# A graph and mixture-of-experts layer on one core: front rebuilt, node work behind the row reads, one-hot matrix by one VectorE comparison

## Chip, cores and metric

One Trainium2 chip, of which the kernel uses one core of eight. The metric is device time in microseconds (us) of one execution, the median of several. TensorE's two clock levels are 1.2 and 2.4 GHz.

## What is computed

3125 nodes with 256 features each and 50,000 edges sorted by destination (`dst`), all in fp32. Cut to what matters:

```python
xn = layernorm(x)
# graph attention, 8 heads of 32; loops are added to the edges
g = layernorm(xn) * ln1_g + ln1_b
h = g @ W
a_src, a_dst = per-head sums of h * att_src, of h * att_dst
e = leaky_relu(a_src[src] + a_dst[dst], 0.2)
ee = exp(e - segment_max(e, dst)[dst])
agg = segment_sum(h[src] * ee, dst) / segment_sum(ee, dst)
o = layernorm(agg + g @ W_res + bias) * ln2_g + ln2_b
graph = o + gelu_tanh(o @ w1 + b1) @ w2 + b2
# linear attention, 4 heads of 32, 4 memory keys and values
q, k, v = split(rmsnorm(xn) @ w_qkv)
context = softmax_over_nodes(k) @ v
mix = rmsnorm((softmax_over_features(q) @ context) @ w_out + b_out) + xn
x = x + graph + mix
# routed experts: top 2 of 8, 256 -> 1024 -> 256 with exact gelu
x = x + moe(layernorm(x))
```

## The kernel before

Nodes lie on the 128 partitions, in 25 tiles (the last one partly filled). The program runs its stages one after the other; each is a block with one written instruction stream for each engine, tied by counting semaphores (`then_inc`, `wait_ge`). `after(engine, sem, n)` waits until the semaphore has n counts, and nothing when n is not positive.

- `setup_and_nodes` (L165): loads, the layer norms, for each tile the normalised rows (`an`, `bn`), their transposes (L613, L618), the products with `W` and `W_res` (L625, 512 columns), with `w_qkv` (L632, L635, L638), the addition of the bias to the residual (L409), the products with the attention vectors (GpSimd, `shares` L309), then the query softmax (L484 and after) and the key softmax with its context. The edge list (L255) is loaded by SP's queue. It leaves `node_am` (the 8 shares of each node and its upper bound of the maximum), the row table in DRAM (`table`, 264 columns: h and the source shares), `agg`, `res`, and the list of work items.
- `exact_maxima` (L695) only works where the bound is far from the true maximum.
- `graph_items` (L805): the edges in 98 groups of 512 (`EG`, four of 128, `JG`). A group touches one or a few tiles of destinations; each pair of group and tile is an item, 122 in all. For a group GpSimd issues four indirect row reads (L861) into one of four slots of `rows`, and SP one broadcast of the destinations `dst_all` (L867). For item i, in the order of the chain:
  - `select_t` (VectorE, L900) compares the destinations with the node number on the partition: one-hot, nodes x edges;
  - `shares` (TensorE, L1001): `ps_am` = one-hot x `node_am`, the destination's shares for each edge;
  - logits (VectorE, four small operations, L923 to L931);
  - the exponential (ScalarE, `weights`, L974, L975);
  - `weigh` (VectorE, L905): rows x weight;
  - `select` (ScalarE, L961): the other one-hot `sel`, edges x nodes, by four absolute differences (L965) and one Relu(1 - d) (L969);
  - `sums` (TensorE, L1011): `ps_sum` = `sel` x `wx`, four products of 264 columns, which the profile counts as eight;
  - `add` (VectorE, L913): into `agg`.
  
  `sel`, `sel_t`, `wx`, `z`, `ps_am` and `ps_sum` have three slots each (`RING`). The steps are software-pipelined: step i of VectorE does the logits of item i, the weighing of i-1, the addition of i-2 and `select_t` of i+2; ScalarE does the exponentials of i and `select` of i+2, which waits until the sums of i-1 have read the slot; TensorE does the sums of i-1 and the shares of i+2.
- `nodes_finish` (L1227): divides `agg` by the weight sums, adds the residual (L1343, L1345), the second layer norm, the mix output with its norm (`query` L1269, `mix` L1285), and then the feed-forward for each tile by `feed_forward` (L1033), in bf16 with a high and a low part of each operand (L1150 makes the low part of the hidden values).
- `route` (L1397), `experts` (L1715) and the output are the same before and after.

## Time and profile before

| what | value |
|---|---|
| time, median of 3 runs | 1441.47 us (1438.17 to 1443.1) |
| the profiled execution's own time | 1438.89 us |
| its span in the profile | 1437.1 us |
| TensorE products / weight loads, busy | 1074.6 / 918.4 us |
| VectorE busy | 920.0 us |
| ScalarE busy | 654.9 us |
| GpSimd busy | 642.9 us |
| mean granted clock of TensorE | 0.871 |

How to read it: PE is TensorE, PEld its weight load, DVE VectorE, ACT ScalarE, POOL GpSimd, SP the engine whose queue issues most DMAs; an engine with a q is its sequencer or queue. L905 is line 905 of the kernel. A granted clock of 1.0 is 2.4 GHz and one of 0.5 is 1.2 GHz; a mean between them is a share of time at each. The busy times overlap, so none of them is the span; which engine sets the pace differs from stage to stage.

### The profile page before, as it was taken

The numbers are of one execution on the slowest core, as the hardware profiler recorded it, in microseconds if no ns is written. First come the engines' busy times: TensorE is split into PE (matmuls) and PEld (weight loads), VectorE is DVE, ScalarE is ACT, GpSimd is POOL, SyncE is SP. The second block draws the span as 40 slices with busy tenths as digits, with TensorE's granted clock in tenths as the row PEclk, the third lists the DMA queues.
The fourth block names the chain that finished last, engine by engine and source line by source line (L and its number), as shares of the span: only waits on it lengthen the run. The fifth ranks groups of instructions, "written<-read, shape, count | busy, mean of one in ns | idle before, by whom it ended". The sixth has DMA issues, their size and how long they took to land. (4 is left out here: it accounts for less than half of the span.)

```text
span 1437.1 us, 31797 instructions
## 1 busy us (share of the span) xinstructions
PE 1074.6 (75%) x7882; PEld 918.4 (64%) x7883; DVE 920.0 (64%) x2023; ACT 654.9 (46%) x1785; POOL 642.9 (45%) x675
## 2 busy tenths in 40 slices
PE   0299648888787878777758999541199999999960
PEld 0177436676676766666537999531089898988960
DVE  2899855676676666666788887389344544444425
ACT  0044344556465555555475666241364454454420
POOL 1088337777777777777540000041523333343220
PEclk9999767899899888899879999555599999999995
DMA  4000325555555555555400000542511111111117
GB/s 146 22 1 0 95 68 152 159 159 162 158 158 158 159 152 156 158 156 161 138 0 2 0 0 0 185 146 78 209 42 44 49 53 44 45 54 48 37 49 252
DMA packets 76754, 138.41 MB, mean 96 GB/s; under 512 B 14392, under 2 KB 44804, under 8 KB 76584
## 3 DMA queue, kind: packets, MB, share of 16 engines
q0 software_dynamic: 24960, 69.80, 17.7%
q1 hardware_dynamic: 48242, 64.94, 14.2%
q10 hardware_dynamic: 3510, 3.20, 0.7%
q8 instruction: 16, 0.26, 0.1%
q14 instruction: 26, 0.21, 0.0%
HBM read 119.31 MB, written 18.58 MB: 96 GB/s over the span
## 5 line engine op out<-in xcount | busy, mean ns | idle before, releaser
L861 POOL DMA_INDIRECT rows<-table,src_i x392 | 377.2, 962 | 160.0 <-issue 114.9
L1011 PE MATMUL ps_sum<-wx,sel 128*128 128x264 f32 x976 | 291.6, 450 | 67.3 <-DVE wx L905 66.9
L1011 PEld LDWEIGHTS ps_sum<-wx,sel 128*128 128x128 f32 x976 | 202.0, 217 | 110.0 <-issue 47.1
L965 ACT ACTIVATE sel<-iota_n,dst_e 128x128 f32 (+1 forms) x488 | 155.9, 390 | 217.2 <-PE ps_sum L1011 203.9
L1001 PEld LDWEIGHTS ps_am<-node_am,sel_t 128*128 128x128 f32 x976 | 140.8, 211 | 63.1 <-issue 46.5
L1121 ACT ACTIVATE e_hf<-e_ps_h,e_b 128x256 f32<-128x256 f32 x256 | 100.1, 473 | 170.4 <-PE e_ps_h L1075 170.4
L1085 PE MATMUL e_ps_y<-w,e_hh 128*128 x1024 | 169.4, 273 | 0.0
L1001 PE MATMUL ps_am<-node_am,sel_t 128*128 (+1 forms) x976 | 132.6, 269 | 42.8 <-DVE sel_t L900 42.8
L1075 PE MATMUL e_ps_h<-e_xh,w 128*128 128x256 bf16 x1024 | 160.3, 274 | 0.5 <-ACT e_hf L1121 0.5
L905 DVE TENSOR_TENSOR wx<-rows,ps_w 128x1024 f32<-128x1024 f32 x122 | 149.0, 1221 | 14.0 <-ACT ps_w L974 7.7
L1768 POOL DMA_INDIRECT slots<-e_y,slot_i x64 | 63.5, 992 | 211.2 <-DVE e_y L1804 201.4
L1150 DVE TENSOR_TENSOR e_hl<-e_hf,e_hh 128x1024 bf16<-128x1024 f32 x64 | 78.4, 1225 | 115.0 <-ACT e_hh L1126 115.0
L1085 PE MATMUL e_ps_y<-w,e_hl 128*128 x512 | 139.6, 273 | 0.0
L900 DVE TENSOR_SCALAR sel_t<-dst_all,node_id 128x512 f32 (+1 forms) x122 | 62.1, 509 | 99.9 <-SPq L872 89.4
L1075 PEld LDWEIGHTS e_ps_h<-e_xh,w 128*128 x1024 | 100.8, 98 | 12.9 <-issue 1.0
L1085 PEld LDWEIGHTS e_ps_y<-w,e_hh 128*128 128x128 bf16 x1024 | 100.2, 98 | 11.6
L1075 PE MATMUL e_ps_h<-e_xl,w 128*128 128x256 bf16 x512 | 98.5, 274 | 0.0
L969 ACT ACTIVATE sel<-sel,ones 128x512 f32<-128x512 f32 x122 | 88.1, 722 | 4.0
L1121 ACT ACTIVATE g_hf<-g_ps_h,fb 128x128 f32<-128x128 f32 x200 | 56.8, 366 | 54.1 <-PE g_ps_h L1075 54.1
L1761 POOL DMA_INDIRECT e_xin<-tokens,token_i x64 | 63.5, 992 | 27.2 <-issue 18.3
L1504 POOL TENSOR_TENSOR w<-r_raw,w 128x2048 bf16<-128x2048 f32 x8 | 37.8, 4720 | 80.2 <-ACT w L1522 80.2
L1491 POOL IOTA tile_no<- 128x128 f32 x1 | 0.2, 236 | 158.3 <-issue 158.3
(332 smaller groups left out, 2095.2 us busy)
## 6 DMA issues: line engine op xcount, KB each, us to landing
dst_all<-dst_f SPq DMA_DIRECT2D x98, 256.0 KB, 3.5
r_raw<-in_L_ffn_W_dram SPq DMA_DIRECT2D x16, 1024.0 KB, 7.5
rows<-table,src_i POOLq DMA_INDIRECT x392
table<-agg SPq DMA_DIRECT2D x1, 3300.0 KB, 11.5
tokens<-r_scratch SPq DMA_DIRECT2D x25, 128.0 KB, 1.8
acc<-in_x_dram SPq DMA_DIRECT2D x2, 1536.0 KB, 6.9
out_dram<-acc ACTq DMA_DIRECT2D x24, 128.0 KB
got<-slots SPq DMA_DIRECT2D x2, 1280.0 KB, 15.5
```

Of the source, the lines that this page charges most:

```text
L861: nc.gpsimd.indirect_dma_start(rows[:, slot, j, :], None, k.table, bass.IndirectOffsetOnAxis(ap=k.src_i[:, j, g:g + 1], axis=0)).then_inc( ...
L905: nc.vector.tensor_tensor(wx[:, s, :, 0:D].rearrange("p j (h d) -> p j h d", h=GH), rows[:, slot, :, 0:D].rearrange("p j (h d) -> p j h d" ...
L965: m = nc.scalar.activation(sel[:, s, j, :], k.iota_n[:, bass.ds(b * P, P)], ACT.Abs, scale=-1.0, bias=k.dst_e[:, j, bass.ds(g, 1)])
L969: nc.scalar.activation(sel[:, s], sel[:, s], ACT.Relu, scale=-1.0, bias=k.ones[:, 0:1]).then_inc(s_sel, 1)
L1001: m = nc.tensor.matmul(ps_am[s][:, j, :], sel_t[:, s, j * P:(j + 1) * P], k.node_am[:, b, :], start=True, stop=True)
L1011: m = nc.tensor.matmul(ps_sum[s][:], sel[:, s, j, :], wx[:, s, j, :], start=(j == 0), stop=(j == JG - 1))
L1075: m = nc.tensor.matmul(ps_h[q][:, b - q * half, :], w1[:, kt, b, :], xx[:, par, kt, :], start=(c == 0), stop=(c == len(steps) - 1))
L1085: m = nc.tensor.matmul(f.ps_y[par][:, v, :], hx[:, par, b, v * P:(v + 1) * P], w2[:, b, :], start=(c == 0), stop=(c == len(steps) - 1))
L1121: m = nc.scalar.activation(hf[:, q, b, :], ps_h[q][:, b, :], gelu, bias=bias[:, q * half + b:q * half + b + 1])
L1150: nc.vector.tensor_tensor(hl[:, par, q * half:(q + 1) * half], hf[:, q], hh[:, par, q * half:(q + 1) * half], ALU.subtract).then_inc(s_h, 1)
L1761: nc.gpsimd.indirect_dma_start(xin[:, i % 2, w, :], None, k.tokens, bass.IndirectOffsetOnAxis(ap=k.token_i[:, n:n + 1], axis=0)).then_inc( ...
L1768: nc.gpsimd.indirect_dma_start(k.slots, bass.IndirectOffsetOnAxis(ap=k.slot_i[:, n:n + 1], axis=0), y[:, i % 2, w, :], None).then_inc(s_st ...
```

## The change

- **Front.** x is loaded and normalised in five chunks of five tiles. One transpose of the normalised rows feeds both branches: ScalarE scales the transposed tile by `ln1_g` and `ln1_b` while it copies it out (`gained`), and a tile has one product of 272 columns (256 of `W` and 16 that hold `W` times the attention vectors, made once by GpSimd, `s_prods`). The per-tile products with the attention vectors on GpSimd and the comparisons that count edges below a tile on VectorE (L413) are gone. ScalarE's queue loads the edge list and the weights.
- **Node work behind the row reads.** The products with `W_res` and `w_qkv`, the addition of the bias, the query and key softmax, the context, the mix output and its statistics, and the base rows are put between the items of `graph_items` (`behind` on each engine, for the node of every second item at first).
- **Item loop.** `sel` is made by one VectorE comparison of 128 x 512 with two inputs behind `select_t`; ScalarE's five operations leave. The logits have three operations in place of four. The shares take `node_am` in three bf16 parts (`am`), 12 products in place of 4 in fp32. `ps_sum` has two slots in place of three. The list of items is unrolled, with one step written for each.
- **Finish.** The division and the residual are done for seven tiles first, and for the other 18 by GpSimd while the feed-forward runs (`rows`, `base`), as are the low parts of its two weights; the norm's multiplication and addition are fused.
- The rest of the program stays.

```diff
-                nc.gpsimd.tensor_tensor(prod[:, par, 0, :], k.agg[:, i, 0:D], att[:, 0, :], ALU.mult)
-                nc.gpsimd.tensor_tensor(prod[:, par, 1, :], k.agg[:, i, 0:D], att[:, 1, :], ALU.mult).then_inc(s_prod, 1)
...
-                nc.vector.tensor_scalar(edge_less[0:GROUPS, :], edge_f[0:GROUPS, 1, :], k.iota_n[0:GROUPS, bass.ds(i * P, 1)],
-                                        0.0, ALU.is_lt, ALU.add, accum_out=below[0:GROUPS, bass.ds(i, 1)]).then_inc(s_less, 1)
...
+            pool.wait_ge(s_w, 16 * 3)
+            for n in range(2):
+                nc.gpsimd.tensor_tensor(prod[:, n], w_h[:, :, 0:D], att[:, n:n + 1, :].to_broadcast([P, KT, D]),
+                                        ALU.mult).then_inc(s_prods, 1)
...
+            for n, v in enumerate((a.src, a.dst)):
+                act.dma_start(edge_i[0:GFULL, n, :], v[0:GFULL * EG].rearrange("(g e) -> g e", e=EG)).then_inc(s_edge, 16)
+                act.dma_start(edge_i[GFULL:GROUPS, n, 0:GREST],
+                              v[GFULL * EG:E].rearrange("(g e) -> g e", g=1)).then_inc(s_edge, 16)
...
+            def gained(t):
+                act.wait_ge(s_turned, t + 1)
+                for kt in range(KT):
+                    m = nc.scalar.activation(k.side[:, t, kt * P:(kt + 1) * P], ps_t[t % 2][:, kt, :], ACT.Identity,
+                                             scale=g1c[:, 0, kt:kt + 1], bias=g1c[:, 1, kt:kt + 1])
+                m.then_inc(s_side, 1)
...
+            def kept(t):
+                act.wait_ge(s_h, t + 1)
+                nc.scalar.copy(k.agg[:, t, :], ps_h[t % 2][:, 0:ROW])
+                nc.scalar.copy(k.node_am[:, t, 0:GH], ps_h[t % 2][:, ROW:ROW + GH]).then_inc(s_evac, 1)
...
-        sel_t = sb("sel_t", [P, RING, EG])
+        sel_t = sb("sel_t", [P, RING, EG], BF16)
...
-        z = sb("z", [P, RING, 4, JG, GH])
+        z = sb("z", [P, RING, 3, JG, GH])
+        am = sb("am", [P, TILES, 3, 2 * GH], BF16)
...
-        ps_sum = [own.enter_context(nc.psum_tensor(f"ps_sum{i}", [P, ROW], F32)) for i in range(RING)]
+        ps_sum = [ps(f"ps_sum{i}", [P, ROW]) for i in range(2)]
...
+            def select(i):
+                b, g = place(i)
+                after(dve, s_sum, i - 2)
+                nc.vector.tensor_tensor(sel[:, i % RING], k.iota_n[:, bass.ds(b * P, P)].unsqueeze(1).to_broadcast([P, JG, P]),
+                                        k.dst_e[:, :, bass.ds(g, 1)].to_broadcast([P, JG, P]), ALU.is_equal).then_inc(s_sel, 1)
...
-                                               op1=ALU.max).then_inc(s_link, 1)
-                dve.wait_ge(s_link, i * 3 + 2)
-                nc.vector.tensor_tensor(zz[:, 2], zz[:, 1], ps_am[s][:, :, GH:2 * GH], ALU.subtract).then_inc(s_link, 1)
-                dve.wait_ge(s_link, i * 3 + 3)
-                nc.vector.tensor_scalar(zz[:, 3], zz[:, 2], 0.0, None, ALU.min).then_inc(s_z, 1)
+                nc.vector.scalar_tensor_tensor(out=z[:, s, 1], in0=z[:, s, 0], scalar=SLOPE, in1=z[:, s, 0], op0=ALU.mult,
+                                               op1=ALU.max).then_inc(s_link, 1)
+                dve.wait_ge(s_link, i * 2 + 2)
+                nc.vector.scalar_tensor_tensor(out=z[:, s, 2], in0=z[:, s, 1], scalar=k.cap[:, 0:1], in1=am_of(s)[:, :, GH:2 * GH],
+                                               op0=ALU.subtract, op1=ALU.subtract).then_inc(s_z, 1)
...
+            def residual(t):
+                dve.wait_ge(s_prod, t + 1)
+                nc.vector.tensor_tensor(k.side[:, t, :], ps_x[2][:, 0:D], k.gbias[:], ALU.add).then_inc(s_res, 1)
...
+                if 0 <= c < CHUNKS and n == 1:
+                    link(nc.vector.tensor_reduce(qtop[:], heads(c), AX_X, ALU.max))
+                    nc.vector.tensor_tensor(heads(c), heads(c), over_d(qtop[:]), ALU.subtract).then_inc(s_q0, 1)
+                if 0 <= c < CHUNKS and n == 3:
+                    dve.wait_ge(s_q1, c + 1)
+                    link(nc.vector.tensor_reduce(qtop[:], heads(c), AX_X, ALU.add))
+                    link(nc.vector.reciprocal(qtop[:], qtop[:]))
+                    nc.vector.tensor_tensor(heads(c), heads(c), over_d(qtop[:]), ALU.mult).then_inc(s_q2, 1)
...
+            def step(i):
+                logits(i)
+                if i >= 1:
+                    weigh(i - 1)
+                if i >= 2:
+                    add(i - 2)
+                if i + 2 < ITEMS:
+                    select_t(i + 2)
+                    select(i + 2)
...
+            link(nc.vector.tensor_copy(am[:, :, 0, :], k.node_am[:]))
+            link(nc.vector.tensor_tensor(am_rest[:], k.node_am[:], am[:, :, 0, :], ALU.subtract))
+            link(nc.vector.tensor_copy(am[:, :, 1, :], am_rest[:]))
+            link(nc.vector.tensor_tensor(am_rest[:], am_rest[:], am[:, :, 1, :], ALU.subtract))
+            nc.vector.tensor_copy(am[:, :, 2, :], am_rest[:]).then_inc(s_split, 1)
...
-            def select(i, s, g, b):
-                after(act, s_sum, i - 2)
-                for j in range(JG):
-                    m = nc.scalar.activation(sel[:, s, j, :], k.iota_n[:, bass.ds(b * P, P)], ACT.Abs, scale=-1.0,
-                                             bias=k.dst_e[:, j, bass.ds(g, 1)])
-                m.then_inc(s_abs, 1)
-                act.wait_ge(s_abs, i + 1)
-                nc.scalar.activation(sel[:, s], sel[:, s], ACT.Relu, scale=-1.0, bias=k.ones[:, 0:1]).then_inc(s_sel, 1)
...
+            def based(t):
+                nc.scalar.activation(k.acc[:, t, :], k.acc[:, t, :], ACT.Identity, scale=k.x_scale[:, t:t + 1],
+                                     bias=k.x_shift[:, t:t + 1])
...
-                for j in range(JG):
-                    m = nc.tensor.matmul(ps_am[s][:, j, :], sel_t[:, s, j * P:(j + 1) * P], k.node_am[:, b, :], start=True,
-                                         stop=True)
-                m.then_inc(s_am, 1)
+                for j in range(JG):
+                    for n in range(3):
+                        m = nc.tensor.matmul(am_of(s)[:, j, :], sel_t[:, s, j * P:(j + 1) * P], am[:, b, n, :], start=(n == 0),
+                                             stop=(n == 2))
+                m.then_inc(s_am, 1)
...
+            def products(t):
+                pe.wait_ge(s_bn_t, t + 1)
+                after(pe, s_qkv, t)
+                after(pe, s_res, t)
+                for to, what in ((0, 0), (MC, 2 * MC)):
+                    for kt in range(KT):
+                        nc.tensor.matmul(ps_x[1][:, to:to + MC], bn_t[:, kt, :], k.w_qkv[:, kt, what:what + MC], start=(kt == 0),
+                                         stop=(kt == KT - 1))
+                for kt in range(KT):
+                    nc.tensor.matmul(ps_x[1][:, D:D + MC], k.w_qkv[:, kt, MC:2 * MC], bn_t[:, kt, :], start=(kt == 0),
+                                     stop=(kt == KT - 1))
+                for kt in range(KT):
+                    m = nc.tensor.matmul(ps_x[2][:, 0:D], k.side[:, t, kt * P:(kt + 1) * P], k.w_res[:, kt, :], start=(kt == 0),
+                                         stop=(kt == KT - 1))
...
-            for t0, t1 in ((0, 13), (13, TILES)):
-                hv = k.agg[:, t0:t1, 0:D].rearrange("p t (h d) -> p t h d", h=GH)
-                link(nc.vector.tensor_tensor(hv, hv, rden[:, t0:t1, :].unsqueeze(3).to_broadcast([P, t1 - t0, GH, GHD]),
-                                             ALU.mult))
-            link(nc.vector.tensor_tensor(k.agg[:, :, 0:D], k.agg[:, :, 0:D], k.res[:], ALU.add))
-            row_stats(nc, dve, link, t, k.agg, 1)
...
+        batches = ((0, 7), (7, 16), (16, TILES))
+        spreads_at = (0, 6, 13)
...
+            def base(i):
+                nc.gpsimd.tensor_tensor(k.acc[:, i, :], k.acc[:, i, :], k.fb2[:], ALU.add)
+                nc.gpsimd.tensor_tensor(k.qv[:, i, :], k.qv[:, i, :], k.gout[:], ALU.mult).then_inc(s_base, 1)
+            def rows(i):
+                n = i - batches[0][1]
+                nc.gpsimd.tensor_tensor(by_head(i, i + 1), by_head(i, i + 1), over_d(i, i + 1), ALU.mult).then_inc(s_over, 1)
+                pool.wait_ge(s_over, n + 1)
+                nc.gpsimd.tensor_tensor(k.agg[:, i, 0:D], k.agg[:, i, 0:D], k.side[:, i, :], ALU.add).then_inc(s_rows, 1)
...
-                link(nc.vector.tensor_tensor(k.agg[:, i, 0:D], k.agg[:, i, 0:D], k.g2[:], ALU.mult))
-                nc.vector.tensor_tensor(xin[:, par, 0, :], k.agg[:, i, 0:D], k.b2n[:], ALU.add).then_inc(s_xin, 1)
-                link(nc.vector.scalar_tensor_tensor(out=k.xn0[:, i, :], in0=k.xn0[:, i, :], scalar=norm[:, bass.ds(i, 1)],
-                                                    in1=k.gout[:], op0=ALU.mult, op1=ALU.mult))
-                link(nc.vector.tensor_tensor(k.acc[:, i, :], k.acc[:, i, :], k.xn0[:, i, :], ALU.add))
-                dve.wait_ge(s_xin, i + 1)
-                nc.vector.tensor_tensor(k.acc[:, i, :], k.acc[:, i, :], xin[:, par, 0, :], ALU.add).then_inc(s_acc, 1)
...
+                link(nc.vector.scalar_tensor_tensor(out=xin[:, par, 0, :], in0=k.agg[:, i, 0:D], scalar=mean[:, i:i + 1],
+                                                    in1=k.g2[:], op0=ALU.subtract, op1=ALU.mult))
+                nc.vector.scalar_tensor_tensor(out=xin[:, par, 0, :], in0=xin[:, par, 0, :], scalar=rstd[:, i:i + 1],
+                                               in1=k.b2n[:], op0=ALU.mult, op1=ALU.add).then_inc(s_xin, 1)
```

VectorE, in the item loop: `wx` is the weighed rows, `agg` the accumulated sums, `sel_t` the first one-hot, `z` the logits. Before, from a weighing to the next logits:

```order
L905 ISA [waits s_w]
L905 TENSOR_TENSOR wx<-rows,ps_w 128x4x256
L913 ISA [waits s_add,s_sum]
L913 TENSOR_TENSOR agg<-agg,ps_sum 128x264
L898 REGISTER_ALU x5
L900 REGISTER_ALU [waits s_am,s_dst_in]
L900 ISA
L900 TENSOR_SCALAR sel_t<-dst_all,node_id 128x512
L923 ISA [waits s_am,s_rows_in]
L923 TENSOR_TENSOR z<-rows,ps_am 128x32
```

The same stretch now, in a step with node work (the `side` row is the addition of the bias to a tile's residual):

```order
L715 ISA [waits s_w]
L715 TENSOR_TENSOR wx<-rows,ps_am 128x4x256
L724 ISA [waits s_add,s_sum]
L724 TENSOR_TENSOR agg<-agg,ps_sum 128x264
L685 REGISTER_ALU x5
L687 REGISTER_ALU [waits s_am,s_dst_in]
L687 ISA
L687 TENSOR_SCALAR sel_t<-dst_all,node_id 128x512
L694 ISA [waits s_sum]
L694 TENSOR_TENSOR sel<-iota_n,dst_e 128x512
L728 TENSOR_TENSOR side<-ps_x,gbias 128x256 [waits g_prod]
L702 ISA [waits s_am,s_rows_in]
```

The comparison L694 with its wait for `s_sum` has come between `select_t` and the next logits, and L728 behind it.

TensorE in the same loop, before: the sums of one item and the shares of another, and nothing else.

```order
L1011 MATMUL ps_sum<-wx,sel 128x264 [waits s_sel,s_add,s_share,s_wx]
L1011 MATMUL ps_sum<-wx,sel 128x264 x3
L1001 REGISTER_ALU [waits s_z,s_sel_t]
L1001 REGISTER_ALU
L1001 ISA
L1001 MATMUL ps_am<-node_am,sel_t 128x16 x4
```

Now, in a step with node work (`bn_t` and `side` are the two transposed inputs, `ps_x` the results):

```order
L916 MATMUL ps_am<-am,sel_t 128x16 x10
L943 MATMUL ps_x<-w_qkv,bn_t 128x128 [waits g_res,g_qkv,g_bn_t]
L943 MATMUL ps_x<-w_qkv,bn_t 128x128 x3
L946 MATMUL ps_x<-bn_t,w_qkv 128x128 x2
L949 MATMUL ps_x<-w_res,side 128x256 x2
L934 MATMUL ps_x<-ident,bn 128x128 [waits g_bn_t,g_bn]
L934 MATMUL ps_x<-ident,bn 128x128
L927 MATMUL ps_sum<-wx,sel 128x264 [waits s_sel,s_add,s_share,s_wx]
L927 MATMUL ps_sum<-wx,sel 128x264 x3
```

The shares have become twelve products (the last ten of them are the first row), and eight products and two transposes of a node tile stand between them and the next sums.

## Rows read from the trace of the kernel before

**Rows 1.** Busy time by stage: length, PE, PEld, DVE, ACT, POOL, clock, DMA, GB/s.

```profile
0.00:199.80 199.80, 113.84 (x600) 81.33 (x601) 152.04 (x394) 59.70 (x209) 76.27 (x117) 0.93 0.16 47
199.80:709.60 509.80, 402.49 (x1952) 339.78 (x1952) 334.23 (x854) 274.14 (x854) 377.17 (x392) 0.87 0.56 155
709.60:755.80 46.20, 24.44 (x75) 13.80 (x75) 41.19 (x76) 29.10 (x106) 23.97 (x25) 0.78 0.15 46
755.80:902.00 146.20, 140.35 (x1850) 132.36 (x1850) 117.40 (x273) 85.31 (x250) 0.00 (x0) 0.98 0.00 1
902.00:1437.10 535.10, 393.48 (x3405) 351.17 (x3405) 275.13 (x428) 206.67 (x366) 165.50 (x141) 0.83 0.27 90
```

**Rows 2.** The costliest groups: busy us, mean ns, idle before (and its releaser).

```profile
L861 POOL DMA_INDIRECT rows<-table,src_i x392 | 377.2, 962 | 160.0 <-issue 114.9
...
L965 ACT ACTIVATE sel<-iota_n,dst_e 128x128 f32 (+1 forms) x488 | 155.9, 390 | 217.2 <-PE ps_sum L1011 203.9
...
L969 ACT ACTIVATE sel<-sel,ones 128x512 f32<-128x512 f32 x122 | 88.1, 722 | 4.0
```

**Rows 3.** Timeline: start, duration, engine, operation, [idle before <-releaser].

```profile
400.13 1.22 DVE L905 TENSOR_TENSOR wx<-rows,ps_w 128x1024 f32<-128x1024 f32 x1
...
401.40 2.05 PE L1011 MATMUL ps_sum<-wx,sel 128*128 128x264 f32 x8 [0.53 <-DVE wx L905]
...
403.88 1.28 ACT L965 ACTIVATE sel<-iota_n,dst_e 128x128 f32 x4 [1.06 <-PE ps_sum L1011]
```

**Rows 4.** Timeline of VectorE at the end of the loop.

```profile
703.71 0.19 DVE L929 TENSOR_TENSOR z<-z,ps_am 128x32 f32<-128x32 f32 x1
703.93 0.18 DVE L931 TENSOR_SCALAR z<-z 128x32 f32<-128x32 f32 x1
704.05 1.22 DVE L905 TENSOR_TENSOR wx<-rows,ps_w 128x1024 f32<-128x1024 f32 x1
705.18 0.42 DVE L913 TENSOR_TENSOR agg<-agg,ps_sum 128x264 f32 x1
...
707.52 0.43 DVE L913 TENSOR_TENSOR agg<-agg,ps_sum 128x264 f32 x1 [0.79 <-PE ps_sum L1011]
```

**Rows 5.** Groups with their forms apart: busy us, mean ns.

```profile
L1150 DVE TENSOR_TENSOR g_hl<-g_hf,g_hh 128x512 bf16<-128x512 f32 x50 | 34.3, 687 | 18.6 <-ACT g_hh L1126 18.6
L409 DVE TENSOR_TENSOR res<-ps_hr,gbias 128x256 f32 x20 | 8.5, 425 | 2.2 <-PE ps_hr L625 0.3
L484 DVE TENSOR_REDUCE qmax<-q 128x100 f32<-128x3200 f32 x1 | 3.5, 3476 | 0.0
```

**Rows 6.** Timeline of TensorE in the front.

```profile
100.17 1.88 PE L625 MATMUL ps_hr<-w_hr,an_t 128*128 128x512 f32 x4
101.89 0.61 PE L632 MATMUL ps_qkv<-w_qkv,bn_t 128*128 128x128 f32 x4
102.34 0.61 PE L635 MATMUL ps_qkv<-w_qkv,bn_t 128*128 128x128 f32 x4
...
103.23 0.38 PE L613 MATMUL ps_a<-ident,an 128*128 128x128 f32 x2
```

**Rows 7.** Timeline of TensorE in the loop, two items behind longer pauses.

```profile
266.20 3.88 PE L1011 MATMUL ps_sum<-wx,sel 128*128 128x264 f32 x8 [2.52 <-DVE wx L905]
387.53 3.77 PE L1011 MATMUL ps_sum<-wx,sel 128*128 128x264 f32 x8 [1.65 <-DVE wx L905]
```

**Rows 8.** Timeline: one of SP's edge loads, and VectorE's first logits.

```profile
6.90 7.39 SPq L255 DMA_DIRECT2D edge_i<-in_dst_dram  x1
...
208.88 0.19 DVE L923 TENSOR_TENSOR z<-rows,ps_am 128x32 f32<-128x32 f32 x1 [0.21 <-issue]
```

**Rows 9.** L393 by line (min/median/max ns), then the timeline of the finish.

```profile
L393 DVE TENSOR_SCALAR an<-xn,mean,rstd x25: 400/739/800, 65.0 to 143.3; 128x256 f32 x20, 128x256 f32<-128x256 f32 x5
...
711.39 7.01 DVE L1343 TENSOR_TENSOR agg<-agg,rden 128x3328 f32<-128x3328 f32 x2
711.53 14.12 POOL L1273 COPY xin<-q 128x128 f32 x4 [0.26 <-issue]
```

More of the change, by code:

```diff
@@ L994, in _, with shares @@
+            act.wait_ge(s_own_z, 1)
+            nc.scalar.activation(own_w[:], own_z[:], ACT.Exp).then_inc(s_own_w, 1)
+            for i in range(ITEMS):
+                weights(i)
+                behind(i)
         @block.tensor
         def _(pe):
-            def shares(i, s, b):
+            block_of = blocks(pe)
+            def shares(i):
+                s = i % RING
+                b = block_of(i)
                 pe.wait_ge(s_sel_t, i + 1)
-                after(pe, s_z, i - 2)
+                after(pe, s_wx, i - 2)
@@ L1033, in feed_forward @@
+            pe.wait_ge(s_split, 1)
+            shares(0)
+            shares(1)
+            for i in range(ITEMS):
+                if i >= 1:
+                    sums(i - 1)
+                if i + 2 < ITEMS:
+                    shares(i + 2)
+                behind(i)
+            sums(ITEMS - 1)
 def feed_forward(nc, sb, ps, sem, n, width, name, gelu, weights, b1, xin, landed, gain, words=None):
@@ L1043, in feed_forward @@
     half = HB // 2
-    xe = sb(name + "_xe", [P, KT, step_rows])
+    xe = None if gain is None else sb(name + "_xe", [P, KT, step_rows])
     xh, xl = (sb(name + v, [P, 2, KT, step_rows], BF16) for v in ("_xh", "_xl"))
@@ L1168, in dve_program @@
         split_h(dve, 0, 0)
-        for i in (1, 2):
+        for i in range(1, 3 if words is not None else n - 2):
             step(i, i % 2)
-        by_pairs(dve, 3, n - 2, step)
+        if words is not None:
+            by_pairs(dve, 3, n - 2, step)
         step(n - 2, n % 2, ahead=False)
```

1266 lines of the change are left out of this document (605 added, 661 removed).

## Prediction

> **What bounds the kernel now.** I read the busy time by stage first [rows 1]. There are five stages: a front of 199.8 us (statistics, node products, keys), the loop over 122 items of 509.8 us, the head of the feed-forward of 46.2 us, its loop over 25 tiles of 146.2 us, and the routed experts with the output, 535.1 us. The last stage keeps its code, so the change is decided in the first 902 us. The profiled execution took 1438.9 us (span 1437.1); the median of the three runs is 1441.5, 0.2% more. I add to 1438.9. A difference of 0.3%, about 4 us, is what a measurement can tell from none.
>
> Next come the costliest groups of instructions [rows 2]. GpSimd issues 392 row reads of 962 ns with some 0.3 us of issue behind each, 1.27 us together, so it needs 498 us of the 510. This sets the 4.1 us per item. The other engines have room: VectorE is busy for 334 of 510 us. TensorE has a granted clock of 0.87 there, which means 26% of the time at 1.2 GHz and the rest at 2.4.
>
> The timeline shows the chain that matters later [rows 3]. When VectorE ends the weighing (L905, 400.13 + 1.22 = 401.35), TensorE starts the summing products (L1011) 0.05 us later. ScalarE, which may overwrite the one-hot matrix only then, starts its five operations at 403.88, 2.53 us after the weighing. That wait is the largest idle time of ScalarE, 203.9 us in all [rows 2], and costs nothing, since nothing else stands behind it on ScalarE: two items are covered by one such round.
>
> **The item loop, where the change costs.** The comparison `sel` moves to VectorE, in order between `select_t` and the next logits. It waits for the same semaphore: the slot of item i+2 of three is read by the sums of item i-1, whose weights VectorE has just made in this same step. So every step is one closed round, with only one item in it:
> - weighing ends to VectorE released by the sums: 2.25 us. At the loop's tail VectorE itself waits so: the weighing ends at 705.27, the add starts at 707.52 [rows 4]. The add and `select_t` lie inside this wait.
> - the comparison: 128x512, two inputs; the nearest row is the subtraction of the same size, 0.69 us [rows 5]; an operation starts some 0.09 us before the one ahead ends (705.18 against 705.27 in [rows 4]), so 0.60 from start to start.
> - logits: now three operations, 0.22 us apart, then the weighing 0.12 us after the last start [rows 4]: 0.56 us.
> - the weighing: 1.22 us.
>
> The sum is 4.62 us, against 4.09 from the row reads. 122 items take 564 us. What ends last is now this round, not the reads. The fourth small operation and the 244 us of one-hot work on ScalarE [rows 2] leave, but neither was on the path, so I price them at nothing beyond the 0.22 us already in the round.
>
> Behind the items comes the node work. On TensorE a node tile costs six 128-column products at 0.22 us, two of 256 columns at 0.45 (half of a 512-column one) and two transposes at 0.11: 2.4 us [rows 6]. These are starts apart (L632 to L635, 0.45 for two products); the transposes' 0.38 for two is recorded with the same overlap of 0.16. TensorE's own round is 1.8 for the sums and at most 1.0 for the shares, so in every second item it is late by some 0.35 us; with VectorE's addition of the residual, 0.42 [rows 5], that is 0.77 x 25 = 19 us. The query softmax brings four passes of 3.5 us [rows 5] and a reciprocal in five pieces, 15 us; the key maximum one more, 3; 25 statistics of 0.4, 10; the context some 2. All of it stands in order on VectorE, so none is hidden. At full clock the loop takes 564 + 19 + 15 + 3 + 10 + 2 = 613 us.
>
> Now the clock. A group of sums that took 2.05 us takes 3.8 at 1.2 GHz [rows 7]. Before, that was absorbed; now it is in the round, 1.75 us for each item that meets it. With the share of before, 26%, this is 122 x 0.26 x 1.75 = 55 us, and 6 more where node products stretch too. Loop: 674 us, against 501 from the first logits at 208.9 [rows 8] to the end at 709.6: **+173 us**. Its ends are 613 (never slow) and 735 (half of the time slow). I take the share of before because TensorE's idle part stays near 40% of a round, more even than before, while the single long pauses go.
>
> The bf16 split of `am` makes the shares 12 small products instead of 4 in fp32. The trace has no 16-column bf16 row. The feed-forward's 72 bf16 products per tile take 0.08 us each (146.2 us over 25 tiles, [rows 1]), so twelve take 1.0; half and double of that are the bounds, 0.5 and 2.0 us, and both end inside the round (1.8 + 2.0 of 4.62). I take it as no change.
>
> **The front.** Before, VectorE passes three times over the rows, TensorE then goes through 25 tiles, and keys, queries and two multiplications by the own weight follow. After, x comes in five chunks and a tile needs 272 columns of products, 1.25 to 1.4 us for ScalarE's four operations. I build it so: the nine loads that ScalarE now issues include four of the edge list, one of which held its queue for 7.4 us [rows 8], so its first root comes at about 16 us; VectorE's five chunks at 6.1 us each and two copies end at 47; five tiles drain by 53; table, items, maxima, 9 us; barrier, 2: the row reads start at 64 instead of 200. The first logits come 22.5 us behind that, not 9, since the comparisons, the bf16 split and the multiplications (7.0 us, as L1343 in [rows 9]) now stand there: 86 us against 208.9 [rows 8], **-123 us**. Bounds: -130 and -108 (edge loads that hold ScalarE for 15 us more).
>
> **The finish.** The head takes 46.2 us before, with whole-width VectorE operations, the norms, and ScalarE's 25 squares ahead of the last root. After, only seven tiles are treated first: 1.4 + 2.0 + 2.0 + 2.4 us, small ones 3.7, norm 1.0, so 12.5 us, and up to 17.5 where the splits on GpSimd get in between: 46.2 - 17.5 is a gain of 28. But GpSimd now works during the loop, and rows show what this costs: L393 goes from 0.40 to 0.74 us where GpSimd works beside it, and four copies on GpSimd took 14.1 us beside the two-input L1343 and L1345 [rows 9]. 86 operations of GpSimd beside a VectorE that has only 0.9 us free per tile, and 13 us of statistics in the loop, give back some 15 us: **-13 us**, between -28 and +5. The Trainium skill ("GPSIMD Engine Reference", Specifications) says that the shared SBUF interface is contended by VectorE instructions with two SBUF inputs. By that rule the new comparison, too, has GpSimd wait, for up to 122 x 0.69 = 84 us; the row reads would then need 583 us, still below 674.
>
> Sum: 1438.9 - 123 + 173 - 13 = **1476 us**, slower by 2.6%.
>
> **Rivals.**
> 1. *TensorE stays at 2.4 GHz* (the other side). For it: the slow groups follow pauses as the 2.52 us at 266.20 [rows 7], and in the new round the pause is about 2.1 us, with node work in it for half of the items. Against: slow groups also follow pauses of 1.65 us, and a round of 4.6 us leaves TensorE idle 40%, where the 4.1 of before left a third. The loop is 613: 1438.9 - 123 + 112 - 13 = 1415 us. It decides the sign below a slow share of about 10%. The Trainium skill ("TensorE: Matmul & The Clock Gate", HAM oscillation) puts the loss down to waits that let the engine go cold between bursts; by that rule, with no long wait left, this rival would be the case.
> 2. *The clock oscillates half of the time*, as each fast stretch leaves more idle: loop 735, 1537 us.
> 3. *The round is no round*: the comparison doesn't wait, and the reads still bound. For it: nothing in the order of instructions; it needs 0.5 us less than my parts. Loop some 515 us: 1438.9 - 123 + 14 - 13 = 1317 us.
>
> **How the numbers follow.** The forecast has 0.58, rival 1 0.18, rival 2 0.15, rival 3 0.04; 0.05 lies between the first and rival 1, near no change. The forecast alone spans 1440 to 1510. With half of rivals 1 and 2, the range is 1415 to 1535. Faster: 0.18 + 0.04; same: 0.05; slower: 0.73.
>
> **What would show it.** In the new profile: the first logits at 80 to 95 us; the comparison L694 as the operation of VectorE with the longest wait, released by `ps_sum`, 122 times at 1 us or more; weighings 4.6 us apart where the clock is full and 6.4 where not; GpSimd waiting for `wx`; a loop of 610 to 735 us. Weighings 4.1 us apart, or GpSimd without waits, would make the loop term wrong; a granted clock near 1.0 makes it rival 1. A finish of over 192 us from the last add to the route would turn its term's sign.

## The result

The changed kernel is **slower by 8.6%**: median 1566.92 us (1559.01 to 1575.4, 4 runs) against 1442.28 us (1438.17 to 1447.32, 4 runs), ratio 1.0863, 95% interval 1.0779 to 1.0948. Forecast was 1476, range 1415 to 1535. The sign and the closed round were right; the size was not, and the result lies outside the range. The profiled execution took 1574.5 us (span 1572.3, granted clock 0.806 in place of 0.871), 7.6 us above the median; the rows and sums below are of this execution.

Busy time by stage of the changed kernel, with the columns of [rows 1]: the front up to the first row read, then up to the first logits, the item loop, the finish with its feed-forward, and the part whose code is unchanged:

```profile
0.00:93.90 93.90, 43.48 (x173) 31.86 (x174) 40.10 (x169) 32.20 (x109) 7.73 (x19) 0.87 0.32 101
93.90:115.40 21.50, 1.35 (x24) 1.10 (x24) 13.54 (x17) 0.84 (x2) 17.54 (x14) 0.50 0.45 131
115.40:850.40 735.00, 505.91 (x3019) 390.43 (x3019) 419.80 (x933) 121.18 (x526) 366.90 (x379) 0.76 0.38 106
850.40:1036.00 185.60, 147.51 (x1850) 137.06 (x1850) 161.27 (x319) 97.90 (x262) 81.47 (x88) 0.91 0.02 6
1036.00:1572.30 536.30, 393.83 (x3406) 351.32 (x3405) 275.34 (x431) 207.00 (x366) 167.19 (x141) 0.83 0.27 89
```

Against [rows 1] and the first logits of [rows 8], term by term:

| term | forecast | measured |
|---|---|---|
| front, to the first logits | -123 | 115.4 - 208.9 = -93.5 |
| item loop | +173 | 735.0 - 500.7 = +234.3 |
| finish and feed-forward | -13 | 185.6 - 192.4 = -6.8 |
| last part, and around the span | 0 | +1.6 |
| sum | +37 | +135.6 |

No engine is busy for more than 69% of the loop, and its clock has gone from 0.87 to 0.76. The costliest groups (busy us, mean ns of one, idle time before it and who ended it) say who waits for whom:

```profile
L638 POOL DMA_INDIRECT rows<-table,src_i x392 | 384.5, 981 | 432.2 <-DVE wx L715 246.3
...
L694 DVE TENSOR_TENSOR sel<-iota_n,dst_e 128x512 f32 x122 | 84.3, 692 | 273.2 <-PE ps_sum L927 273.2
L816 ACT ACTIVATE ps_am<-z 128x32 f32<-128x32 f32 x122 | 24.5, 201 | 587.2 <-DVE z L708 587.2
```

The comparison L694 is VectorE's great wait, 273 us of idle time ahead of it, all released by TensorE's sums. GpSimd, whose reads set the pace before, now stands 246 us waiting for the weighing. The five ScalarE operations are gone, and ScalarE waits for VectorE's logits. VectorE's timeline shows the round, first at full clock, then at half:

```profile
178.20 1.21 DVE L715 TENSOR_TENSOR wx<-rows,ps_am 128x1024 f32<-128x1024 f32 x1
...
181.68 0.69 DVE L694 TENSOR_TENSOR sel<-iota_n,dst_e 128x512 f32 x1 [0.78 <-PE ps_sum L927]
182.29 0.18 DVE L702 TENSOR_TENSOR z<-rows,ps_am 128x32 f32<-128x32 f32 x1
...
182.90 1.22 DVE L715 TENSOR_TENSOR wx<-rows,ps_am 128x1024 f32<-128x1024 f32 x1
...
770.61 1.21 DVE L715 TENSOR_TENSOR wx<-rows,ps_am 128x1024 f32<-128x1024 f32 x1
...
775.78 0.69 DVE L694 TENSOR_TENSOR sel<-iota_n,dst_e 128x512 f32 x1 [3.22 <-PE ps_sum L927]
...
777.32 1.21 DVE L715 TENSOR_TENSOR wx<-rows,ps_am 128x1024 f32<-128x1024 f32 x1
```

The upper round is 182.90 - 178.20 = 4.70 us: 2.27 from the end of the weighing to the comparison (forecast 2.25), 0.61 for the comparison, 0.61 for the logits, 1.21 for the weighing. In the lower one the comparison starts 3.96 us after the weighing ends, and the round is 6.71, of which 0.34 are a tile's statistics; slow rounds without node work on VectorE are 6.54. Of the 121 distances between weighings, 79 are over 5.8 us.

### The profile page after: what moved, and what is told of

It is laid out like the page before. It is cut to its first block and busy times, and to the rows that moved or that the text cites. A ratio compares the mean times of both kernels' runs of the same rounds, so it can differ in the third digit from the quotient of the medians.

```text
span 1572.3 us, 28774 instructions
## 1 busy us (share of the span) xinstructions
PE 1092.1 (69%) x8471; PEld 911.8 (58%) x8472; DVE 910.1 (58%) x1868; ACT 459.1 (29%) x1264; POOL 640.8 (41%) x639
## 5 line engine op out<-in xcount | busy, mean ns | idle before, releaser
L638 POOL DMA_INDIRECT rows<-table,src_i x392 | 384.5, 981 | 432.2 <-DVE wx L715 246.3
L927 PE MATMUL ps_sum<-wx,sel 128*128 128x264 f32 x976 | 368.2, 542 | 226.5 <-DVE wx L715 226.4
L927 PEld LDWEIGHTS ps_sum<-wx,sel 128*128 128x128 f32 x976 | 246.4, 264 | 303.6 <-DVE wx L715 249.5
L694 DVE TENSOR_TENSOR sel<-iota_n,dst_e 128x512 f32 x122 | 84.3, 692 | 273.2 <-PE ps_sum L927 273.2
L816 ACT ACTIVATE ps_am<-z 128x32 f32<-128x32 f32 x122 | 24.5, 201 | 587.2 <-DVE z L708 587.2
L715 DVE TENSOR_TENSOR wx<-rows,ps_am 128x1024 f32<-128x1024 f32 x122 | 148.0, 1213 | 0.0
L916 PEld LDWEIGHTS ps_am<-am,sel_t 128*128 128x128 bf16 x1464 | 62.1, 103 | 63.8 <-issue 48.0
L687 DVE TENSOR_SCALAR sel_t<-dst_all,node_id 128x512 bf16 x122 | 59.3, 486 | 38.2 <-SPq L649 37.7
L916 PE MATMUL ps_am<-am,sel_t 128*128 x1464 | 59.3, 173 | 30.0 <-DVE am L792 21.4
L1107 ACT CAST e_hh<-e_hf 128x1024 bf16<-128x1024 f32 x64 | 66.9, 1045 | 3.1
```

The lines of the kernel that those rows point to most:

```text
L638: nc.gpsimd.indirect_dma_start(rows[:, slot, j, :], None, k.table, bass.IndirectOffsetOnAxis(ap=k.src_i[:, j, g:g + 1], axis=0)).then_inc( ...
L694: nc.vector.tensor_tensor(sel[:, i % RING], k.iota_n[:, bass.ds(b * P, P)].unsqueeze(1).to_broadcast([P, JG, P]), k.dst_e[:, :, bass.ds(g, ...
L715: nc.vector.tensor_tensor(wx[:, s, :, 0:D].rearrange("p j (h d) -> p j h d", h=GH), rows[:, g & (GRING - 1), :, 0:D].rearrange("p j (h d) ...
L916: m = nc.tensor.matmul(am_of(s)[:, j, :], sel_t[:, s, j * P:(j + 1) * P], am[:, b, n, :], start=(n == 0), stop=(n == 2))
L927: m = nc.tensor.matmul(ps_sum[i % 2][:], sel[:, s, j, :], wx[:, s, j, :], start=(j == 0), stop=(j == JG - 1))
L1107: nc.scalar.copy(hh[:, par, q * half:(q + 1) * half], hf[:, q]).then_inc(s_hhi, 1)
```

## The experiments

The theory: each item is one closed round over VectorE, ScalarE and TensorE, because the comparison for item i+2 waits on VectorE for the sums of i-1. Its first rival: the node work behind the reads makes the loop long. Its second: TensorE's clock, which falls for a reason of its own. Every ratio is to the kernel before, run beside it on the same chip.

**e1: the comparison one item ahead.** The slot that it overwrites was read a step ago.

```diff
                 if i + 2 < ITEMS:
                     select_t(i + 2)
-                    select(i + 2)
+                if i + 1 < ITEMS:
+                    select(i + 1)
```

> Only the order on VectorE changes: the comparison in step i makes the one-hot of item i+1 in place of i+2, so the slot that it overwrites was read by the sums of item i-2, which ended a step ago. Theory of the round (the comparison's wait for the sums of i-1 closes each item): the wait of sel for ps_sum falls from 273 us to under 20, the weighings go to the row reads' pace of about 4.1 us outside the node and key steps, the loop takes 500 to 550 us in place of 735, and the whole 1360 to 1400 us. Rival, the clock: TensorE stays slow for some 60% of the items and its own work (sums 3.8, shares 0.8, node products 5.0 at 1.2 GHz) bounds the loop at 620 to 680 us; the whole 1480 to 1540. Rival, the node work: the loop stays at 700 us or more, 1540 or more.

Measured: 1346.66 us, ratio 0.9335 (0.9299 to 0.9371), so 220 us less than the changed kernel and even below the expected 1360 to 1400. The loop's row, with the columns of [rows 1]:

```profile
115.00:622.20 507.20, 403.37 (x3019) 322.08 (x3019) 415.40 (x934) 122.74 (x526) 378.27 (x380) 0.93 0.55 153
```

As many TensorE instructions as before the edit (3019), in 403 us of busy time in place of 506: the clock is 0.93. The comparison no longer waits for the sums:

```profile
L694 DVE TENSOR_TENSOR sel<-iota_n,dst_e 128x512 f32 x122 | 83.5, 685 | 0.0
```

VectorE is as busy as in the changed kernel (415 against 420 us) and none of it is on the path, since 392 reads again take nearly all of the 507 us. Both rivals fell in the form in which they were stated. `ps_sum` with two slots is no cause either, since e1 keeps it.

**e2: the one-hot on ScalarE again,** two items ahead, the rest as changed: VectorE's step loses `select`, ScalarE's gets it back with its four differences and the Relu.

```diff
                     select_t(i + 2)
-                    select(i + 2)
...
                 weights(i)
+                if i + 2 < ITEMS:
+                    select(i + 2)
                 behind(i)
```

> The one-hot goes back to ScalarE (four differences and a Relu, lookahead of two items, as before the change), all else is the changed kernel. Theory of the round: VectorE no longer waits for the sums of i-1 before the next logits, the loop falls to 510 to 570 us, the whole to 1370 to 1430 us. Rival, the node work: it costs as much with the comparison elsewhere, the whole stays above 1500. Rival, the clock: weighings over 5.8 us stay in half of the steps, 1480 to 1540.

Measured: 1341.96 us, ratio 0.9303 (0.9265 to 0.9341). ScalarE waits 141 us for the sums there. Something of this is passed on, as VectorE's weighing now waits for ScalarE's exponentials in some items, 46 us in all (0.5 in e1):

```profile
L709 DVE TENSOR_TENSOR wx<-rows,ps_am 128x1024 f32<-128x1024 f32 x122 | 148.3, 1215 | 47.8 <-ACT ps_am L821 46.0 <-issue 1.7
```

But it doesn't add up item by item, since the row reads still set the pace. From the first logits to the last addition the loop took 507.4 us, below the expected 510 and 7 more than the 500.7 of the kernel before: nearly all of the node work is hidden.

**e3: the kernel before, with the comparison alone** moved to VectorE, two items ahead (L961 to L969 removed, `select` as in the change behind `select_t`).

> The kernel before with one part of the change: the comparison on VectorE behind select_t, two items ahead. Theory of the round: each item takes 2.25 + 0.60 + 0.78 + 1.22 = 4.85 us at full clock and 6.7 at half clock; the loop grows from 501 to 592 at full clock and to 690 to 720 if half of it is slow; the whole 1530 to 1650 us. Rival, the node work as the cause: the loop stays within 15 us of before, 1425 to 1455.

Measured: 1765.91 us, ratio 1.2248 (1.2192 to 1.2303), much more than expected. The loop's row and three rows of VectorE's timeline:

```profile
210.00:1034.00 824.00, 587.58 (x1933) 483.86 (x1934) 404.58 (x972) 42.52 (x244) 375.80 (x386) 0.62 0.34 94
```

```profile
399.63 1.22 DVE L910 TENSOR_TENSOR wx<-rows,ps_w 128x1024 f32<-128x1024 f32 x1
...
404.97 0.69 DVE L905 TENSOR_TENSOR sel<-iota_n,dst_e 128x512 f32 x1 [3.17 <-PE ps_sum L1006]
...
406.36 1.22 DVE L910 TENSOR_TENSOR wx<-rows,ps_w 128x1024 f32<-128x1024 f32 x1
```

The round is 6.73 us here, and 108 of 121 distances are over 5.8: the clock is 0.62 in the loop, where the same kernel without the edit has 0.87. Not all of it is the round and its clock: this loop is still written in turns of six steps, and every sixth round, 20 in all, takes 8.1 to 8.8 us, some 1.8 more than 6.73 and about 35 us together. The changed kernel's unrolled list has no such turns. Even so, one part of the change, without any node work, costs more than the whole change.

**e10: the same comparison, one item ahead** (the lines against e3).

```diff
                     select_t(i + 2, (s + 2) % RING, g, g & (GRING - 1), b(2))
-                    select(i + 2, (s + 2) % RING, g, b(2))
+                if one:
+                    select(i + 1, (s + 1) % RING, group(dve, i + 1, b(1)), b(1))
```

> The kernel of e3_before_cmp with the comparison made one item ahead in place of two. Theory of the round: the comparison itself costs nothing, VectorE has room beside the row reads; the loop is back at 500 to 512 us and the whole at 1435 to 1450, 320 us less than e3 and the same as before. If the comparison costs by itself (0.6 us of VectorE an item, or GpSimd slowed by its two inputs): 1455 to 1510.

Measured: 1458.67 us, ratio 1.0109 (1.0083 to 1.0135). The 307 us of e3 are gone, but not all: the expectation of no cost was wrong by some 14 us, and the lower part of the rival's range holds. The read's group shows it, beside [rows 2]:

```profile
L861 POOL DMA_INDIRECT rows<-table,src_i x392 | 387.6, 989 | 164.0 <-issue 118.5 <-POOLq L698 37.5 <-DVE wx L910 8.0
```

The mean read goes from 962 to 989 ns (10.4 us over 392), while the median stays at 946: single reads take 1.36 us. The last read starts 513 us after the first, in place of 499. The same shows between e1 and e2, 1009 against 976 ns:

```profile
L638 POOL DMA_INDIRECT rows<-table,src_i x392 | 395.7, 1009 | 205.5 <-issue 110.9 <-POOLq L466 82.0 <-DVE wx L715 12.6
```

```profile
L639 POOL DMA_INDIRECT rows<-table,src_i x392 | 382.5, 976 | 215.0 <-issue 110.2 <-POOLq L466 80.9 <-DVE wx L709 23.8
```

So kernels with the two-input comparison on VectorE have the longer reads, by 10.4 / 122 = 0.09 us for each comparison of 0.69. Within e10 the 155 reads that overlap a comparison in time take 1053 ns on average, the other 237 take 947. But it isn't so in every kernel: in e4, below, 133 reads overlap a comparison and take 964 ns, against 969 for the rest. What else a read must meet to be slowed is open. The direction in e10, e1 and e2 is that of the rule that the prediction cited from the Trainium skill ("GPSIMD Engine Reference", Specifications). The prediction had allowed for up to the whole of the comparison's time; e10 puts the price at an eighth of it.

**e8: the changed kernel without the node work** in the loop (`behind` dropped on every engine).

> The changed kernel (lookahead of two), with the node work of all engines left out of the item loop (products with w_qkv and W_res, residual, query and key softmax, context, mix and its statistics; the rows that the finish reads are filled with a constant at the end). Theory of the round: each item still takes 4.70 us at full clock and 6.54 at half; TensorE now has less to do in it, and if its clock follows that, three quarters of the rounds are slow as in e3_before_cmp (0.62): 122 x 6.1 = 740 us, the whole 1560 to 1600 us although work is left out. If the clock stays at 0.76: 122 x 5.6 = 690, 1520 to 1550. Rival, the node work as what made the loop long: 500 to 575 us, the whole 1340 to 1420.

Measured: 1590.58 us, ratio 1.1037 (1.1 to 1.1074). Work has been left out, and the kernel is 24 us slower than the changed one; 5.6 us of this are the filling with a constant, and the last sum is added at 864.7 us in place of 850.3. The loop:

```profile
115.00:865.00 750.00, 466.91 (x2409) 346.06 (x2405) 379.65 (x844) 42.17 (x242) 364.32 (x377) 0.62 0.38 103
```

TensorE runs 2409 instructions in place of 3019, at a clock of 0.62 in place of 0.76, and 102 of 121 rounds are over 5.8 us. The longest wait of TensorE for the weighing is 2.7 us (list of waits: us in total, times, longest):

```profile
PE ps_sum L929 <- DVE wx L715: 282.3, 120, 2.7
```

The rival of the node work is dead: in the round it costs less than it gives back through the clock. The forecast of 1560 to 1600 for this case held.

**e4, e9 and e11: TensorE kept at work in the round.** The shares' products are repeated before the real ones, with the same result: 5 times over in e9 (the diff), 2 in e4, 8 in e11; e9 and e11 go on from e8.

```diff
+                for j in 5 * list(range(JG)):
+                    for n in range(3):
+                        nc.tensor.matmul(am_of(s)[:, j, :], sel_t[:, s, j * P:(j + 1) * P], am[:, b, n, :], start=(n == 0),
+                                         stop=(n == 2))
```

> The changed kernel; TensorE repeats the twelve small bf16 products of the shares once more before the real ones twice over (24 more products per item, some 0.8 us of them at full clock), in the time in which it waits for the weighing. It computes the same. If the clock falls because TensorE idles in the round: the granted clock of the loop goes from 0.76 to 0.9 or more, slow rounds of 6.5 us become rare, the loop 630 to 670, the whole 1460 to 1510. If the clock doesn't follow this idle time: the share of slow rounds stays and they are no shorter, the whole 1560 to 1600.

Measured, with the node work in place: 1540.73 us, ratio 1.0686 (1.0637 to 1.0735), 26 us less than the changed kernel although TensorE does more. The clock of the whole went from 0.806 to 0.842. It is between the two expectations. In the 49 rounds from the first to the last residual 5 are over 5.8 us, where the changed kernel has 23; in the 67 behind them it is 47 against 52, hardly a change.

> The kernel of e8_no_nodes (round kept, node work left out, so its output lacks the same parts), and TensorE repeats the twelve small products of the shares five times more in each item, some 2.3 us of 60 products at full clock, in the time in which it waited for the weighing. If the clock falls because TensorE idles in the round: nearly no slow rounds, 4.7 us each, the loop about 575 to 600 us, the whole 1415 to 1450, 140 to 170 us less than e8 although work is added. If the clock has another cause (the long pauses at some items, the row reads): three quarters of the rounds stay slow and the added products make them longer, the whole 1590 or more.

Measured: 1505.4 us, ratio 1.0429 (1.0383 to 1.0475), 85 us less than e8, where 140 to 170 were expected. The loop:

```profile
115.00:775.00 660.00, 555.21 (x9616) 466.22 (x9616) 385.33 (x852) 42.54 (x244) 367.57 (x379) 0.82 0.42 119
```

> The kernel of e9_filled with eight repetitions of the shares' products in each item in place of five (96 instead of 60 added products, 2.8 us at full clock), so that TensorE's last idle part of a round, 0.83 us in e9, is filled too. If the clock falls because TensorE idles in the round: the loop's clock goes from 0.82 to 0.95 or more, the rounds to 4.7 to 5.1 us, the loop to 580 to 620 in place of 655, the whole 1425 to 1470. If the remaining slow rounds have another cause: the clock stays near 0.82, and the rounds, now bound by TensorE where it is slow, get longer: 1510 or more.

Measured: 1471.26 us, ratio 1.0204 (1.0155 to 1.0252); 1425 to 1470 was expected if TensorE's idle time is the cause, 1510 or more if not. The loop:

```profile
115.00:735.00 620.00, 617.46 (x13935) 549.95 (x13936) 382.48 (x846) 42.20 (x242) 368.25 (x378) 0.90 0.45 127
```

From e8 over e9 to e11 only products whose result is not new were added (0, 60 and 96 an item): the clock goes 0.62, 0.82, 0.90, the rounds over 5.8 us 102, 44, 33 of 121, the whole 1591, 1505, 1471 us (two executions of each). The rounds at full clock are 4.70 us in all three, 5 of them in e8, some 50 in e9 and some 80 in e11, so the added work lies in time that was idle, and what it takes away is slow rounds. That the clock falls for lack of TensorE work in the round is shown by this. That idle time by itself sets the clock is not: in e11 TensorE is recorded busy for 617 of 620 us and has 0.90, in e1 for 403 of 507 and has 0.93. So something else counts too, perhaps which work fills the round or where in it. That is open, and with it why 33 slow rounds are left in e11. I had taken the effect to be all or nothing, and it is gradual.

**e5, e6 and e7: the front.** On top of e1; e5 moves the four edge loads from ScalarE's queue to SP's behind x, e6 changes VectorE's order (`sums` are a chunk's statistics, `scaled` its normalised rows), e7 does both.

```diff
-            act.wait_ge(s_set, 3)
-            for n, v in enumerate((a.src, a.dst)):
-                act.dma_start(edge_i[0:GFULL, n, :], v[0:GFULL * EG].rearrange("(g e) -> g e", e=EG)).then_inc(s_edge, 16)
...
+            sp.wait_ge(s_set, 3)
+            for n, v in enumerate((a.src, a.dst)):
+                sp.dma_start(edge_i[0:GFULL, n, :], v[0:GFULL * EG].rearrange("(g e) -> g e", e=EG)).then_inc(s_edge, 16)
...
+            sums(1)
             scaled(0)
-            sums(1)
+            sums(2)
             scaled(1)
...
-            sums(2)
+            sums(3)
             scaled(2)
-            sums(3)
...
+            sums(4)
             scaled(3)
-            sums(4)
             scaled(4)
```

> The kernel of e1_look1 (lookahead of one), and the four edge loads go from ScalarE's queue to SP's, behind the loads of x. Theory: ScalarE's first root came at 24.7 us only because its queue was held by these loads; now it comes at 9 to 13 us, the first logits at 101 to 104 in place of 115, the whole 1332 to 1336 us. Rival: the loads of x or SP's later loads set the front; then under 5 us are gained (1342 to 1347).

> The kernel of e1_look1, and VectorE makes the statistics of a chunk of x before it scales the chunk ahead of it, so that TensorE and ScalarE have tiles during the next statistics. Theory: the pauses of 3.5 to 4.6 us at four chunk borders, in which TensorE waits for the next scaled tile, go: 10 to 15 us less, 1332 to 1337 us. Rival: the tiles are bound by ScalarE and TensorE themselves (1.2 to 2.2 us a tile) and the statistics only move: under 4 us (1343 to 1347).

> Both edits of e5_edge_sp and e6_ahead. If they are separate terms the gains add: 22 to 29 us, 1318 to 1325 us, the first logits at 88 to 93 us, near the 86 of the prediction. If one hides behind the other, the result is that of the better one, 1332 to 1337.

Measured: e5 1343.55 us, ratio 0.9317 (0.9294 to 0.934); e6 1329.59, 0.9229 (0.9206 to 0.9252); e7 1328.82, 0.9214 (0.9188 to 0.924). Beside e1's 0.9335 (0.9299 to 0.9371), e5 is a gain of 3 us that its interval does not separate from none, e6 is one of 17 (15 by the ratios), and the two do not add: e5's rival and e7's second case held, and e6 gained somewhat more than its 10 to 15. In the changed kernel's front ScalarE's queue and the first chunks read so:

```profile
11.91 11.43 ACTq L385 DMA_DIRECT2D edge_i<-in_dst_dram  x1
23.37 1.28 ACT L391 ACT_TABLE_LOAD   x1 [23.24 <-issue]
24.66 0.21 ACT L391 ACTIVATE root<-var 128x5 f32<-128x5 f32 x1
...
31.11 2.18 PE L431 MATMUL ps_h<-w_h,side 128*128 128x272 f32 x4 [3.77 <-ACT side L396]
...
42.55 2.18 PE L431 MATMUL ps_h<-w_h,side 128*128 128x272 f32 x4 [3.58 <-ACT side L396]
```

The root waits until 24.7 us behind the loads' issue. But e5, whose first root comes at 9.2 us, stops at the next place: VectorE's conversion of the edge list, in order among the chunks, now waits for the loads themselves. Its first logits come at 108.1 us in place of 115.0.

```profile
32.48 0.69 DVE L298 CAST edge_f<-edge_i 128x1024 f32<-128x1024 int32 x1 [5.59 <-DMA edge_i<-in_dst_dram]
```

The larger term is the pause of TensorE at each of the four borders between chunks of five tiles, 2.8 to 3.8 us, behind three of which its products run at half clock (2.18 us a tile; 1.08 at full). VectorE makes the next statistics only when the last tile of a chunk has been scaled, and that waits for transposes to free a slot. In e6 the tiles follow each other without that pause, the first logits come at 95.5 us, and the row reads start at 74.7 in place of 93.9. The first logits come 19.5 us earlier by this order alone, two thirds of the 29 us by which the front missed its forecast.

**e12: the best of these together,** the one-hot on ScalarE as in e2 and the front of e7.

> The changed kernel with the one-hot on ScalarE again (as e2_act_sel), the edge loads on SP's queue and the statistics a chunk ahead (as e7_front2). The gains of e2 and e7 should add: 1342 - 17 = 1325 us. Theory: with the round gone and the row reads as the bound, the engine of the one-hot is worth no more than the row reads' slowing beside VectorE (e10: 10 us in 392 reads; e1 against e2: 3 us), so it ties with e7 or is up to 10 us better: 1318 to 1328. Rival: ScalarE's 244 us of one-hot collide with its node work in the loop, 1330 or more.

Measured: 1323.99 us, ratio 0.9177 (0.9153 to 0.9202), the lowest median of this study, 8.2% under the kernel before. It is 4.8 us below e7 by the medians, and e2 was 4.7 below e1, but in both pairs the intervals overlap, so neither is a clear gain. Clear is e10 alone, where the comparison on VectorE costs 14 us against the five operations on ScalarE.

## Why the prediction missed

- **What bounds the kernel before.** The row reads at 1.27 us: right. e1 and e2 return to them (507 us for 392), with all the node work beside them.
- **The round.** Right, part by part: 4.70 us against 4.62 (its parts add up to 4.63), 2.27 of it the wait that [rows 4] had given as 2.25. It decided the sign of the result: taking it away (e1) changed 1566.9 to 1346.7 us.
- **The price of a slow item.** 1.75 us, from [rows 7]: measured 6.54 - 4.70 = 1.84. Right.
- **The share of slow items. This step failed.** I kept the 26% of the kernel before, "because TensorE's idle part stays near 40% of a round, more even than before, while the single long pauses go". The loop had 0.76, which is 48% of its time at 1.2 GHz, and 79 of its 121 rounds, 65%, were long. Two things were wrong. The reason contradicts the prediction's own rival 1, by which the round leaves TensorE idle for 40% and the 4.1 us of before left a third: there is more idle time in every item, not as much, and e3 (0.87 to 0.62 by one edit) and the row e8, e9, e11 show what that does. And a share of time was used as a share of items. The two agreed before (24% of the summing groups ran mostly at 1.2 GHz), but not here (64%). This is 735 - 674 = 61 us of the miss.

  The loop's length is that of rival 2, "half of the time slow", which I had given 0.15. Its kind was right; that it agrees to the microsecond is luck, since 65% of the rounds were long, but if the 613 us at full clock hold, by only (735 - 613) / 79 = 1.54 us each on average.

  The Trainium skill's "TensorE: Matmul & The Clock Gate", which the prediction cited in rival 1 for long waits, tells right behind that (A second HAM failure mode: psum-queue depth-cycling) of a kernel whose TensorE stops so often for so short a time between groups of products that its clock swings between both levels. The cause there, cycling through the banks of PSUM, the memory that takes TensorE's results, is another one. What it tells of the clock is the case here: e8 has 0.62, and no wait for the weighing is over 2.7 us.
- **The node work.** 19 us on TensorE and VectorE, 30 for the passes. VectorE's node operations in the loop take 44 us, against 40 of the 49 that lay on VectorE. TensorE's lateness of 0.35 us does not follow from its own terms (1.8 + 1.0 + 2.4 - 4.62 is 0.58), and it isn't there: rounds at full clock with node products and no node work on VectorE are 4.70 us, those with a residual or a statistic 5.03 (+0.33). As the cause of the slowing the node work is excluded by e8.
- **The front.** 86 us forecast, 115.4 measured. The stretch from the first read to the first logits was right (22.5 against 21.5). The row reads start at 93.9 and not at 64. The first root comes at 24.7 us and not at 16, of which e5 gives back 7 us at the first logits; the larger part is that I gave VectorE's chunks 6.1 us each, with the tiles draining beside them, where they are in series with the tiles (some 11 us a chunk). It is the same error that I avoided in the loop: an in-order engine waiting, between two pieces of work, for the consumer of the first.
- **The finish.** The head took 16 us (850.4 to the first transposes at 866.4) against 17.5 forecast, and the feed-forward's loop grew by 23 where I had 15. The term is -6.8 in place of -13.

The 15 stood for GpSimd and VectorE slowing each other. The timeline shows it at the head of the feed-forward's loop:

```profile
857.95 2.50 POOL L1218 TENSOR_TENSOR acc<-acc,fb 128x256 f32<-128x256 f32 x1
...
865.86 0.48 DVE L1316 SCALAR_TENSOR_TENSOR xin<-xin,fin_rstd,b2n 128x256 f32<-128x256 f32 x1
...
866.47 4.18 POOL L1231 TENSOR_TENSOR w2l<-raw,w2h 128x2048 bf16<-128x2048 f32 x1 [5.34 <-ACT w2h L1264]
866.77 4.16 DVE L1316 SCALAR_TENSOR_TENSOR xin<-xin,fin_rstd,b2n 128x256 f32<-128x256 f32 x1
870.61 0.90 POOL L1218 TENSOR_TENSOR acc<-acc,fb 128x256 f32<-128x256 f32 x1
```

One operation of VectorE took 4.16 us beside GpSimd's split of a weight, where the same one had taken 0.48 just before. GpSimd's addition took 2.50 us beside a whole-width operation of VectorE and 0.90 with little beside it. Over this stretch VectorE is busy for 146.1 us, against 117.4 in the kernel before, and TensorE's waits for its low parts grew from 4.0 to 21.1 us. How much of the 23 us is this slowing, and how much the added work, no run separates.

The miss adds up: 29.4 in the front, 61 in the loop, 6 in the finish and 2 at the end are 98 us, from 1476 to 1574.

## What to carry to other kernels

When an operation moves to an engine that also works later in the same item, look at the semaphore that it waits for, not at its duration: the same wait for the same sums cost nearly nothing on ScalarE and 225 us on VectorE (e2), and making the one-hot one item ahead in place of two, with the same three slots, gave 220 back (e1). A fourth slot was not tried. A closed round costs twice, once through its length and once through the clock, which was lower the less TensorE had to do in the same round, so it must not be priced with the clock of the kernel before. And a lookahead is not better because it is longer: with a fixed number of slots, one more item ahead is one item less of slack for the slot's last reader.

## What was not expected of the hardware

- The granted clock falls under rounds that leave TensorE idle for some 2 us in each (2.35 on average in e8, none over 2.7): 0.87 to 0.62 in e3, and a kernel with less TensorE work (e8) is slower than the one with more. Products of no use raise it from 0.62 to 0.90 (e11) and save 119 us, though with TensorE busy nearly all the time the clock is still not 1.0.
- Reads issued by GpSimd take 989 ns on average beside the comparisons on VectorE and 962 without (e10), 1009 against 976 in e1 and e2, with a median of 946 in each of these; single ones take longer. In e4 no such slowing is seen (967 ns).
- An operation of VectorE took 4.16 us in place of 0.48 while GpSimd worked beside it on a 128x2048 operation.
- One DMA issue of a partial edge row held ScalarE's queue for 11.4 us in the changed kernel and SP's for 7.4 us before [rows 8].
